# Written-out instruction order and plain score-operand transfers in a two-layer token mixer

### What does this kernel compute?

```python
x = L0_attn_x
xn = _layernorm(x)
s = _L0_attn_ref(xn, ...)            # q,k = elu+1; q @ (k^T v), divided by q @ sum(k); then w_out
g = _silu(_L0_ffn_ref(xn, ...))
x = x + s * g
xn = _layernorm(x)
s = _L1_attn_ref(xn, ...)
g = _silu(_L1_ffn_ref(xn, ...))
x = x + s * g

def _L0_ffn_ref(x, ...):             # per token, over pairs of heads
    h = _rmsnorm(x, gamma1)
    q = h @ Wq + bq ; k, v = split((h @ Wdown + bdown) @ Wup + bup)
    att = softmax(einsum('bthd,btgd->bthg', q, k) / sqrt(HD))
    x = x + einsum('bthg,btgd->bthd', att, v) @ Wo + bo
    h2 = _rmsnorm(x, gamma2) ; gate = softmax(h2 @ Wg + bg)
    return x + einsum('btd,edf,bte->btf', h2, We, gate)

def _L1_attn_ref(x, ...):
    q, k, v = _lora(x, ...)          # 16 heads of 8
    s = q k^T / sqrt(dh) + slope[h] * (i - j), -1e30 where j > i
    return (softmax(s) @ v) @ Wp.T
```

### What was edited?

The loops over tiles in the programs of the five engines give way to a list of calls, in another order, from the first statistics on. The calls on each engine are the same. In the transfers, a query part is stored three times (nine stores of 32 KB for a query tile, in place of three) and loaded once in place of three broadcast loads; a key group is loaded by three plain transfers in place of one broadcast. One semaphore counts all stores of a query tile or a key piece. `maxima_rows(1)` and `maxima_rows(2)` stand ahead of the loads of key piece 1, and the last key group of piece 0 stands between two stores of the second query tile. On VectorE, `scores_max(0)` to `sums_inverse(0)` come ahead of `mean_weights`; on ScalarE, `softmax_exp(0)` comes ahead of `linear_exps(0)`; on TensorE, the first `unit_scores` come ahead of the last tile's head transpose. All other calls of the layer-0 tiles and of the 48 units are laid in a like manner.

```diff
+        split_q = nc.dram_tensor("split_q", [QT, PARTS, PARTS, D, P], BF16, kind="Internal").ap()
         split_k = nc.dram_tensor("split_k", [PIECES, PARTS, D, W], BF16, kind="Internal").ap()
...
-        stored_q = [[sem(f"stored_q{i}_{part}") for part in range(PARTS)] for i in range(QT)]
-        stored_k = [[sem(f"stored_k{i}_{part}") for part in range(PARTS)] for i in range(PIECES)]
+        stored_q = [sem(f"stored_q{i}") for i in range(QT)]
+        stored_k = [sem(f"stored_k{i}") for i in range(PIECES)]
...
-            def store_queries(qt):
-                for part, split in enumerate((part1, part2, part3)):
-                    sp.wait_ge(split, 2 * qt + 1)
-                    sp.dma_start(split_q[qt, part], parts_q[:, part, rows_at(qt)]).then_inc(stored_q[qt][part], 16)
-
-            def load_queries(qt):
-                for part in range(PARTS):
-                    sp.wait_ge(stored_q[qt][part], 16)
-                    src = split_q[qt, part].rearrange("(d h) t -> d (h t)", d=HD)
-                    sp.dma_start(qa[part * BLOCK:(part + 1) * BLOCK, qt].rearrange("r h t -> r (h t)"),
-                                 src.unsqueeze(0).broadcast_to([PARTS, HD, H * P])).then_inc(rows_q[qt], 16)
-
-            def store_keys(piece):
-                for part, split in enumerate((part1, part2, part3)):
-                    sp.wait_ge(split, 2 * piece + 2)
-                    sp.dma_start(split_k[piece, part], parts_k[:, piece, part]).then_inc(stored_k[piece][part], 16)
-
-            def load_keys(piece):
-                for part in range(PARTS):
-                    sp.wait_ge(stored_k[piece][part], 16)
-                for g in range(NQ):
-                    heads = slice(g * QUAD, (g + 1) * QUAD)
-                    src = split_k[piece].rearrange("a (d h) t -> (a d) h t", d=HD)[:, heads]
-                    sp.dma_start(ka[0:ROW_ALIBI, piece, heads],
-                                 src.unsqueeze(0).broadcast_to([PARTS, BLOCK, QUAD, W])).then_inc(rows_k[piece][g], 16)
+            def store_query(qt, part):
+                sp.wait_ge((part1, part2, part3)[part], 2 * qt + 1)
+                for copy in range(PARTS):
+                    sp.dma_start(split_q[qt, part, copy], parts_q[:, part, rows_at(qt)]).then_inc(stored_q[qt], 16)
+
+            def load_query(qt):
+                sp.wait_ge(stored_q[qt], 16 * PARTS * PARTS)
+                sp.dma_start(qa[0:ROW_ALIBI, qt].rearrange("r h t -> r (h t)"),
+                             split_q[qt].rearrange("a c (d h) t -> (a c d) (h t)", d=HD)).then_inc(rows_q[qt], 16)
+
+            def store_key(piece, part):
+                sp.wait_ge((part1, part2, part3)[part], 2 * piece + 2)
+                sp.dma_start(split_k[piece, part], parts_k[:, piece, part]).then_inc(stored_k[piece], 16)
+
+            def load_key(piece, g):
+                sp.wait_ge(stored_k[piece], 16 * PARTS)
+                heads = slice(g * QUAD, (g + 1) * QUAD)
+                src = split_k[piece].rearrange("a (d h) t -> (a d) h t", d=HD)[:, heads].rearrange("r h t -> r (h t)")
+                for block in range(PARTS):
+                    dst = ka[block * BLOCK:(block + 1) * BLOCK, piece, heads].rearrange("r h t -> r (h t)")
+                    sp.dma_start(dst, src).then_inc(rows_k[piece][g], 16)
...
-            store_queries(0)
-            load_queries(0)
-            store_keys(0)
-            load_keys(0)
-            store_queries(1)
-            load_queries(1)
-            maxima_rows(0)
-            store_keys(1)
-            load_keys(1)
-            for oct_ in range(1, UNITS // OCT):
-                maxima_rows(oct_)
-            out_t = out.rearrange("(k p) d -> p k d", p=P)
...
+            store_query(0, 0)
+            store_query(0, 1)
+            store_query(0, 2)
+            load_query(0)
+            store_key(0, 0)
+            store_key(0, 1)
+            store_key(0, 2)
+            load_key(0, 0)
+            load_key(0, 1)
+            load_key(0, 2)
+            store_query(1, 0)
+            store_query(1, 1)
+            load_key(0, 3)
+            store_query(1, 2)
+            load_query(1)
+            maxima_rows(0)
+            maxima_rows(1)
+            store_key(1, 0)
+            store_key(1, 1)
+            store_key(1, 2)
+            maxima_rows(2)
+            load_key(1, 0)
+            load_key(1, 1)
+            maxima_rows(3)
+            load_key(1, 2)
+            load_key(1, 3)
+            maxima_rows(4)
+            maxima_rows(5)
+            store_output(0)
+            store_output(1)
...
             folded_weights()
             statistics(1)
             token_qkv(0)
+            output_bias_parts()
             token_qkv(1)
+            scores_max(0)
+            scores_shift(0)
+            sums(0)
+            sums_inverse(0)
             mean_weights()
-            for n in range(1, STEADY):
-                if live(n - 3):
-                    weighted(n - 3, 1)
-                if live(n - 5):
...
-                pe.wait_ge(rows_q[qt], 16 * PARTS)
-                pe.wait_ge(rows_k[piece][head // QUAD], 16)
+                pe.wait_ge(rows_q[qt], 16)
+                pe.wait_ge(rows_k[piece][head // QUAD], 16 * PARTS)
...
+            project_queries(1)
             logits(6)
             back(6)
-            project_values(4)
             experts(6)
-            project_queries(1)
+            unit_scores(0)
+            unit_scores(1)
             transpose_heads(7)
-            linear_output(2)
             transpose1(5)
+            unit_scores(2)
+            unit_scores(3)
             output_projection(7)
             project_values(5)
...
-            for group, (lo, hi) in enumerate(T_GROUPS):
-                for t in range(lo, hi):
-                    normalise(t)
-                copy_xT(group)
+            normalise(0)
+            normalise(1)
+            copy_xT(0)
+            normalise(2)
+            normalise(3)
+            normalise(4)
+            normalise(5)
+            normalise(6)
+            normalise(7)
+            copy_xT(1)
+            copy_xT(2)
+            late_weights()
+            softmax_exp(0)
             linear_exps(0)
-            late_weights()
-            for n in range(1, STEADY):
-                if n == 5:
```

More of the change, by code:

```diff
@@ new lines, in _ @@
+            elu(0)
+            layer1_weights()
+            ternary_weights()
+            token_qkv(2)
+            elu(1)
+            scores_max(1)
+            scores_shift(1)
+            weighted(0, 0)
+            weighted(0, 1)
+            sums(1)
+            normalise_heads(0)
+            sums_inverse(1)
+            key_value_sums()
+            scores_max(2)
+            scores_shift(2)
+            token_qkv(3)
+            weighted(1, 0)
+            weighted(1, 1)
+            ffn_bias(0)
@@ new lines, in _ @@
+            mean_square(0)
+            linear_quotients(0)
+            normalise_heads(1)
+            sums(2)
+            gate_logits(0)
+            logits_max(0)
+            linear_quotients(1)
+            gate_factor(0)
+            ffn_bias(1)
+            token_qkv(4)
+            sums_inverse(2)
+            weighted(2, 0)
+            weighted(2, 1)
+            normalise_heads(2)
+            combine(0)
+            scores_max(3)
+            scores_shift(3)
+            add_x2(0)
@@ new lines, in _ @@
+            mean_square(1)
+            silu(0)
+            gate_logits(1)
+            sums(3)
+            gated(0)
+            logits_max(1)
+            new_x(0)
+            new_statistics(0)
+            linear_quotients(2)
+            gate_factor(1)
+            token_qkv(5)
+            weighted(3, 0)
+            shift1(0)
+            weighted(3, 1)
+            sums_inverse(3)
+            scores_max(4)
+            scores_shift(4)
+            mean_square(2)
+            normalise_heads(3)
@@ new lines, in _ @@
+            combine(1)
+            add_x2(1)
+            gate_logits(2)
+            logits_max(2)
+            gate_factor(2)
+            sums(4)
+            silu(1)
+            gated(1)
+            sums_inverse(4)
+            new_x(1)
+            new_statistics(1)
+            token_qkv(6)
+            weighted(4, 0)
+            shift1(1)
+            scores_max(5)
+            scores_shift(5)
+            weighted(4, 1)
+            normalise_heads(4)
+            mean_square(3)
+            combine(2)
@@ new lines, in _ @@
+            add_x2(2)
+            gate_logits(3)
+            logits_max(3)
+            silu(2)
+            gated(2)
+            new_x(2)
+            new_statistics(2)
+            split_rest(Q0)
+            gate_factor(3)
+            shift1(2)
+            token_qkv(7)
+            weighted(5, 0)
+            scores_max(6)
+            weighted(5, 1)
+            sums(5)
+            split_last(Q0)
+            mean_square(4)
+            scores_shift(6)
+            combine(3)
+            add_x2(3)
@@ L841, in _ @@
```

(385 more changed lines are left out.)

258 lines of the change are left out of this document (49 added, 209 removed).

### What did one profiled run look like?

One profiled execution on the slowest core, in us unless ns is written; L12 is line 12 of the kernel. 1 busy time (PEld: TensorE's weight loads), 2 busy tenths in 40 slices (PEclk: granted clock), 3 DMA queues, 4 the chain that ended last, 5 costly groups with the idle time before them and its releaser, 6 DMA issues. The chain is left out here.

```text
span 203.1 us, 3606 instructions; the slowest of 8 cores (196.4 to 203.1 us)
## 1 busy us (share of the span) xinstructions
PE 151.6 (75%) x1101; PEld 102.0 (50%) x1101; DVE 140.2 (69%) x392; ACT 95.2 (47%) x277; POOL 86.5 (43%) x63
## 2 busy tenths in 40 slices
PE   0478995999978988897564753859801998889991
PEld 0224873778746565675223220324501675658880
DVE  2366779699788988887994759765920389897313
ACT  2125430511646374765667531627500368954750
POOL 7359527779999999995911200000000000010000
PEclk9999999699999999999999665585975599999997
DMA  5598000000000000000021121131111000000000
GB/s 117 116 262 202 6 0 0 3 0 0 2 0 3 0 0 3 0 10 6 19 99 28 61 91 78 41 117 36 73 79 49 4 0 5 6 1 3 4 11 18
DMA packets 6134, 7.90 MB, mean 39 GB/s; under 512 B 2239, under 2 KB 4992, under 8 KB 6104
## 3 DMA queue, kind: packets, MB, share of 16 engines
q1 hardware_dynamic: 5540, 7.11, 11.6%
q10 hardware_dynamic: 576, 0.56, 1.5%
HBM read 6.51 MB, written 1.11 MB: 38 GB/s over the span
## 5 line engine op out<-in xcount | busy, mean ns | idle before, releaser
L1820 POOL TENSOR_TENSOR prod<-att,qkv 128x1024 f32<-128x1024 f32 x16 | 37.8, 2383 | 8.9 <-ACT att L1511 8.9
L1093 PE MATMUL p_C<-prod,w_a 128*128 128x256 f32 x128 | 32.0, 395 | 0.3 <-DVE att L534 0.3
L1612 ACT ACTIVATE prod<-p_M 128x386 f32<-128x386 f32 (+1 forms) x42 | 21.1, 534 | 23.2 <-PE p_M L1199 22.4
L1811 POOL TENSOR_TENSOR prod<-qkv 128x1024 f32<-128x1024 f32 x16 | 30.6, 1934 | 1.3 <-DVE qkv L522 1.3
L1170 PE MATMUL p_S<-ka,qa 75*128 75x512 bf16 x48 | 21.1, 447 | 10.4 <-DVE m L716 5.9
L716 DVE CUSTOM_DVE_ANT_0 prod<-p_S,masks 128x512 f32<-128x512 f32 x32 | 21.5, 687 | 8.1 <-PE p_S L1170 7.6
L1093 PEld LDWEIGHTS p_C<-prod,w_a 128*128 128x128 f32 x128 | 24.4, 199 | 4.2 <-issue 1.0
L1838 POOL TENSOR_TENSOR hrstd<-hve,half 128x1 f32<-128x1 f32 x2 | 1.1, 540 | 45.7 <-DVE hve L693 45.7
L550 DVE TENSOR_REDUCE p_B<-prod 128x64 f32<-128x1024 f32 x16 | 19.5, 1216 | 1.1 <-POOL prod L1820 1.1
L1569 ACT ACTIVATE em<-p_M,ge 128x128 f32<-128x128 f32 x64 | 18.4, 502 | 0.9 <-ACT ge L1561 0.9
L1196 PE MATMUL p_M<-masks 128*128 128x386 bf16 x26 | 10.2, 394 | 10.2 <-DMA qa<-mpart 10.2
(11 more groups left out here) (213 smaller groups left out, 299.7 us busy)
## 6 DMA issues: line engine op xcount, KB each, us to landing
ka<-split_k SPq DMA_DIRECT2D x8, 288.0 KB
w_c<-in_w_c SPq DMA_DIRECT2D x1, 768.0 KB
split_k<-parts_k SPq DMA_DIRECT2D x6, 128.0 KB, 2.4
w_b<-in_w_b SPq DMA_DIRECT2D x1, 644.0 KB
qa<-split_q SPq DMA_DIRECT2D x6, 96.0 KB
x_sb<-in_x SPq DMA_DIRECT2D x1, 384.0 KB, 7.7
b_ffn<-in_b_ffn SPq DMA_DIRECT2D x1, 320.0 KB
ka<-in_k_rows SPq DMA_DIRECT2D x1, 288.0 KB
```

What stands on the lines that cost most here:

```text
L1093: last = nc.tensor.matmul(c_sc.rearrange("p (h g) -> p h g", g=H), ident, products[:, d], start=(d == 0), stop=(d == HD - 1))
L1612: nc.scalar.activation(pr[:, u % (2 * QUAD), 0:wide], e_bank(u)[:, 0:wide], ACT.Exp).then_inc(e_ok, 1)
L1811: nc.gpsimd.tensor_tensor(dst[:, :, d, :], q[:, :, d].unsqueeze(3).broadcast_to([P, H, HD // 2, H]), k[:, d, :].unsqueeze(1).broadcast_to( ...
L1820: nc.gpsimd.tensor_tensor(prod[:, t % 2, 1, part * HALF:(part + 1) * HALF].rearrange("p (h d g) -> p h d g", g=H, d=HD), w.unsqueeze(2).br ...
```

### What were the times without the change?

| | |
|---|---|
| time, median of 3 | 207.85 us (204.87 to 207.93) |
| the profiled execution's own time | 205.17 us |
| its span, slowest core | 203.1 us (the eight: 196.4 to 203.1) |
| TensorE busy | 151.6 us (75%) |
| VectorE busy | 140.2 us (69%) |
| ScalarE busy | 95.2 us (47%) |
| GpSimd busy | 86.5 us (43%) |
| data moved | 7.90 MB in 6134 packets |

### Did it help?

The kernel now needs 13.4% less time.

The kernel after takes 179.14 us (median of 4, 179.04 to 179.53); the kernel before, on the same chip, 207.89 us. The ratio is 0.866, with a 95% interval of 0.857 to 0.876, so 28.8 us are gone. The profiled execution took 179.1 us. In some executions of every kernel the cores of one die are granted a lower clock and take longer; the ratios and their intervals leave these executions out, the medians in us do not.

What follows compares the result with a forecast made beforehand. Bounds: GpSimd's products until about 100 us, then queries, keys and maxima through DRAM, and TensorE from 157 us. Sum: 204.5 - 4 - 7 - 2 + 1, given as 190.5; forecast 191.5 us, range 183 to 203.

Steps and rivals of the forecast that it cites:

- The base of 204.5: Whole kernel: the time in us of the run before, as profiled and timed, from which the forecast subtracted its savings.
- The transfers: Last tiles and key loads: mixed-in unit scores and plain loads with longer runs save 2 us together.
- The middle term: From 136 to 157 us: second oct's maxima rows, issued earlier, land in about 3.5 us, not 11.99; 7 us saved.
- The start term: Kernel start: GpSimd's first attention products wait 6.4 us for the first softmax exponential; the new order saves 4 us.
- The first score units: Middle of the kernel: the first key load was said to hold the first score units for 11.64 us.
- The last stage is TensorE's own work and gives nothing back: From 157 us on: TensorE is busy 16.8 of 18 us, so no saving; given as reason for saying 191.5 us.
- The counter-charge of 1 us: SyncE queue: tripled query stores and key loads, with second queries' loads still before the first maxima, cost 1 us.

### Why was the prediction right on the direction and wrong on the size?

**Main cause.** The gain of 28.8 us has two parts of like size. With the transfers alone changed and every call left in place, the kernel took 193.4 us for 207.0, 13.6 us less; with the order alone changed it took 189.3 us, 17.8 us less. Each is known to some 2 to 3 us. Together they give 28.8, 2.6 less than the sum. The transfers act because their plain loads run on more DMA engines at once; the order acts because the keys are sent earlier and the units stand ready for them.

**The sum.** The terms as written, 204.5 - 4 - 7 - 2 + 1, give 192.5 us and not 190.5. The base of 204.5 stands in no row: the profiled execution took 205.2 us and the median is 207.9. Neither slip explains the miss, as both are small beside the 12.4 us between 191.5 and 179.1.

**The transfers (forecast: 2 us for plain loads and mixed-in units together, less 1 us for more stores) were mis-sized: 13.6 us.** The forecast expected longer contiguous runs from the plain loads. There are none: the trace has 720 packets of 4,096 bytes in the kernel before and in the kernel after, with a median of 0.159 us each during the first key loads. What it missed is how few DMA engines the old loads used. A key load of before read DRAM as three zero-stride copies of 24 rows (the same rows, read three times), so its outermost dimension was three. From 110 to 120 us, with loads outstanding throughout, the DMA engines were busy for a fifth, at 63 GB/s (stretch; busy us of TensorE, its weight loads, VectorE, ScalarE, GpSimd; granted clock, DMA share, GB/s):

```profile
110.00:120.00 10.00, 7.00 (x19) 3.06 (x19) 6.47 (x23) 5.64 (x23) 1.08 (x2) 0.76 0.20 63
```

Three of sixteen engines would be a share of 0.19. The packets show the width directly: in this stretch, while any 4,096-byte packet is in flight, there are three of them for 94% of the time and never more than four; with the plain loads, from 98 to 102 us of the kernel after, it is 9.3 in the mean and up to 13. Each of these old loads ends in three packets of 4 bytes, at 116.8, 120.6, 124.3 and 128.1 us. On the whole queue there are 623 of these before and 1,085 after; the difference of 462 is just what comes out if a transfer leaves one on every engine that it uses, 3 for an old load, 12 for a plain one and 16 for a query store. The plain loads, with 24 rows outermost, ran at a share of 0.54 and 149 GB/s. That the outermost dimension is the cause, and not the broadcast or the number of loads, is shown by one padding row behind each part in DRAM: the loads stayed plain, with the same bytes, but their source became [3, 24, ...] again; the share fell to 0.16 with 2.9 packets in flight in the mean, the 4-byte packets fell to 851, and the time rose from 179.1 to 190.3 us, where the new order with the old broadcast loads stands (189.3). The Trainium skill, page "DMA: Bandwidth & Descriptors", section "Why a DMA increments its semaphore by 16 and not by 1", says that the slowest dimension above one of each side decides, by the largest count up to 16 that divides both; its closing table warns of a leading zero-stride broadcast. By that rule the old loads run on 3 engines and the plain ones on 12 of 16, and the packets of the traces agree; an estimate by it for the share of the plain loads is 0.75 at most, and 0.54 to 0.57 was measured.

**The middle term (forecast: 7 us, from issuing the second oct's maxima rows ahead of the key loads) failed in its mechanism.** That one move in the kernel before gave 207.6 us for 205.7. The wait went to the third oct's rows, which landed in 14.34 us behind the delayed loads, and TensorE was held 10.8 us by them in place of 8.9 by the second's. The rows were late because the loads ahead of them drained slowly, not because of their place: with the old order and the plain loads, they stood behind twelve loads and landed in 3.2 us, for 11.99 before. The step that failed took a long queue for a matter of position, when its rate was the fault. The largest term of the sum thus rested on a mechanism that gives nothing alone; that the direction still came right, by terms priced low or not at all, was partly luck.

**The start term (forecast: 4 us of GpSimd's 6.4 us wait for the first softmax) held in size:** GpSimd's waits for a softmax, 8.9 us in all, are gone, and its last products ended at 96.0 us for 101.1, 5.1 us earlier. Its first products start later (16.7 us for 14.0), as the statistics of the other tiles came 1.4 us later and one root of 1.3 us now stands ahead of them, and its waits for VectorE's projected rows are 4.5 us for 1.3, so not all of the 6.4 us came through. This start term was not run by itself.

**The first score units (forecast: held for 11.64 us by the first key load) were misread.** They began 8.6 us after that load was issued; the 11.64 us run from the issue of the second load to its landing, and TensorE waited 1.1 us of them.

**The order's other gain was not in the sum.** Between GpSimd's last products and the first key load's issue another 5.9 us fell away (7.6 to 1.7 us). From the first unit scores to the transposed maxima of the first oct it was 10.8 us and became 7.4 us, as the last tiles' calls are put off among the units and no unit waits for its keys. Seen by runs with the new transfers: the new order of tiles alone gives 5.9 us, the new order of units alone 1.6 (within the noise), both 14.3. The forecast added pieces; here one half makes the operands early and the other has engines ready for them.

**"The last stage is TensorE's own work and gives nothing back" was wrong.** From the first exponents to the end the kernel took 58.1 us for 67.2. Over the whole kernel the same 1101 matmuls were busy 143.9 us for 151.6. The slowest core's mean granted clock was 0.935 for 0.893. In the profile before, TensorE was busy 9.0 of the 15 us from 121 to 136 us, and from 137 to 142 us, busy throughout, it was granted 0.50 (1.2 GHz); after, busy 13.7 of those 15 us, it was granted 1.00 (2.4 GHz) from 136 to 157 us. The kernel after shows the same order of events once: busy 0.5 of the 3 us from 95 to 98 us, then granted 0.50 from 98 to 102. So the work itself became shorter beside the waits. That fewer waits brought the higher clock is a reading of these two profiles and was not tried by itself, nor was how much of the end it gives.

**The counter-charge of 1 us** for nine query stores and twelve key loads was not tried by itself. The stores' landing took 1.7 us in the median, at most 2.4, where three stores behind the slow key loads took up to 16.3. How the 13.6 us divide between key loads and query loads was not tried.

### What carries over to other kernels?

Before a long landing is put down to what stands ahead of it in the queue, divide: if the DMA share stays near a small fraction of sixteenths (0.19 is three) with work queued, the shape of the loads limits them, and moving one may only hand the wait on. Put a large dimension outermost on both sides of a transfer; one padding row can undo it, and three plain transfers can beat one broadcast of the same bytes. A new order should be priced with its halves together: what comes earlier is worth something only where its consumers stand ready, here 14.3 us for both against 5.9 and 1.6, the last within the noise.

### What did the runs show of the hardware that was not expected?

- Issuing costs by shape. A load with three outermost (broadcast or padded) took the SyncE queue a median of 0.68 to 0.72 us, a plain one 0.36 to 0.42. The twelve plain loads of a key piece kept it 4.8 and 6.1 us (old order), the four broadcast ones of the kernel before 3.8 and 3.6.
- The same packets of 4,096 bytes went at 50 GB/s and a DMA share of 0.16 from a source with three outermost, and at 149 GB/s and 0.54 with 24 rows outermost. Width over the engines, and not packet size, set the rate.
- Packets of 4 bytes seem to count engines: the 623, 1,085 and 851 of them on the SyncE queue (before, after, padded) differ by just what 3, 12 or 16 for each transfer give.
- The order of ScalarE's calls set how many activation tables it loads, 1.28 us each: five with the old order (before, and with the transfers alone changed), three with the new (after, and with the order alone changed).
